# Linear attention computed token-major, with the middle layernorm taken per token from PSUM

**Trace summary.** One profiled execution on the slowest core, in us unless ns is written; L12 is line 12 of the kernel. 1 busy time (PEld: TensorE's weight loads), 2 busy tenths in 40 slices (PEclk: granted clock), 3 DMA queues, 4 the chain that ended last, 5 costly groups with the idle time before them and its releaser, 6 DMA issues.

```text
span 1597.9 us, 19421 instructions; the slowest of 8 cores (1583.8 to 1597.9 us)
## 1 busy us (share of the span) xinstructions
PE 1516.1 (95%) x7136; PEld 689.9 (43%) x7136; DVE 598.2 (37%) x949; ACT 426.5 (27%) x644; POOL 10.4 (1%) x23
## 2 busy tenths in 40 slices
PE   5559999989979999999999999999999999999999
PEld 2224444434434444444444444444444444444444
DVE  4435675347656887778830110110010100101101
ACT  3111221244364443445013022032031130230320
POOL 0000000000000000000000000000000000000000
PEclk9779999999989999999999999999999999999999
DMA  9896635554645534769930121111101202200101
GB/s 299 208 191 146 172 107 104 118 121 109 130 142 174 150 98 133 175 158 225 157 106 7 53 73 34 40 60 40 61 33 53 79 1 59 73 6 35 66 14 40
DMA packets 136123, 161.75 MB, mean 101 GB/s; under 512 B 98272, under 2 KB 98272, under 8 KB 132576
## 3 DMA queue, kind: packets, MB, share of 16 engines
q1 hardware_dynamic: 133296, 137.44, 30.4%
q0 software_dynamic: 2736, 23.07, 8.6%
HBM read 109.12 MB, written 50.33 MB: 100 GB/s over the span
## 4 chain that ended last, share of the span: by engine, by line
PE 87%; DMA 5%; DVE 4%; SPq 2%; issue 1%; ACT 1%; DVEq 0%; ACTq 0%; POOLq 0%
PE psum L304 28%; PE psum L296 25%; PE psum L227 13%; PE psum L249 13%; PE psum L389 4%; DMA w<-w1t 2%; DMA ln<-ln_tm 2%; DMA e_raw<-ln_d 1%; DVE w L818 1%; SPq L869 1%; PE psum L277 1%; PE psum L285 1%; PE psum L268 1%; DVE bn L609 1%; PE psum L258 1%
## 5 line engine op out<-in xcount | busy, mean ns | idle before, releaser
L296 PE MATMUL psum<-l3c,w 128*128 128x512 bf16 x2048 | 443.8, 379 | 2.8 <-ACT h_sb L555 2.8
L304 PE MATMUL psum<-w,h_sb 128*128 128x512 bf16 x2048 | 443.3, 379 | 1.2 <-DVE w L818 1.2
L555 ACT ACTIVATE h_sb<-psum,cf 128x512 bf16<-128x512 f32 x256 | 175.2, 687 | 637.3 <-PE psum L296 637.2
L296 PEld LDWEIGHTS psum<-l3c,w 128*128 128x128 bf16 x2048 | 200.2, 98 | 244.9 <-issue 3.8
L304 PEld LDWEIGHTS psum<-w,h_sb 128*128 128x128 bf16 x2048 | 200.3, 98 | 243.1 <-issue 1.7
L836 DVE TENSOR_TENSOR outc<-psum,x_sb 128x512 f32<-128x512 f32 x64 | 43.7, 691 | 645.1 <-PE psum L304 642.0
L249 PE MATMUL psum<-wk_sb,ln 128*128 128x512 bf16 x512 | 122.1, 395 | 30.1 <-DMA ln<-ln_tm 25.1
L249 PE MATMUL psum<-wv_sb,ln 128*128 128x512 bf16 x512 | 119.6, 389 | 11.4 <-DVE wv_sb L658 7.3
L227 PE MATMUL psum<-ln,wq_sb 128*128 128x512 bf16 x512 | 115.1, 384 | 10.8 <-ACT q_sb L494 10.8
L227 PE MATMUL psum<-ln,wu_sb 128*128 128x512 bf16 x512 | 120.0, 382 | 0.0
L389 PE MATMUL psum<-wo_sb,prod 128*128 128x512 bf16 x512 | 116.5, 379 | 2.0 <-ACT ub L514 1.6
(11 more groups left out here) (72 smaller groups left out, 722.9 us busy)
## 6 DMA issues: line engine op xcount, KB each, us to landing
x_sb<-x_d SPq DMA_DIRECT2D x8, 2048.0 KB, 9.1
out<-outc SPq DMA_DIRECT2D x64, 256.0 KB, 2.1
xr<-x SPq DMA_DIRECT2D x7, 2048.0 KB, 12.1
stage<-wkv SPq DMA_DIRECT2D x8, 1024.0 KB, 15.8
xa<-x SPq DMA_DIRECT2D x4, 2048.0 KB, 18.4
ln_d<-ln_tm SPq DMA_DIRECT2D x8, 1024.0 KB, 13.7
w<-w1t POOLq DMA_DIRECT2D x8, 1024.0 KB, 12.0
x_sb<-x SPq DMA_DIRECT2D x4, 2048.0 KB, 13.8
```

The source lines that it names most:

```text
L296: mm = e.matmul(b, w[:, k * 512 + (jc % 4) * 128:k * 512 + (jc % 4 + 1) * 128], ch(l3c[t % 2], k), start=(k == 0), stop=(k == 7), skip_gro ...
L304: return e.matmul(bank(b), h_sb[:, jc * T + u * 128:jc * T + (u + 1) * 128], w2_sb[jc // 4][:, (jc % 4) * D + hf * 512:(jc % 4) * D + (hf ...
L555: e.activation(h_sb[:, jc * T:(jc + 1) * T], bank(bank_of[("h", t, jc)]), AF.Gelu, bias=b1s[:, jc:jc + 1]).then_inc(a_h, 1)
```

**Timings so far.**

- time, median of 3 runs (lowest to highest): 1599.03 us (1597.91 to 1600.63)
- the profiled execution's own time: 1599.65 us
- its span on the slowest core (all cores): 1597.9 us (1583.8 to 1597.9)
- TensorE matmul busy: 1516.1 us, 95%
- VectorE busy: 598.2 us, 37%
- ScalarE busy: 426.5 us, 27%
- TensorE busy from 576 to 622 us (one tile of the second stage): 45.77 of 46.00 us
- VectorE, ScalarE busy in the same stretch: 36.58 and 21.55 us
- mean busy share of the 16 DMA engines there: 0.44
- granted TensorE clock there, and over the span: 1.00 and 0.982

**Reference program.**

```python
a = layernorm(x)
q, k = relu(a @ Wq + bq), relu(a @ Wk + bk)      # per head
v, u = a @ Wv + bv, a @ Wu + bu
kv   = clip(abs(k.T @ v), 0.01, 100) * sign(k.T @ v)   # 64x64 per head, over all tokens
out  = q @ kv                                    # per head, then heads side by side
out  = layernorm(out) * ln_w + ln_b              # the middle layernorm, over 1024 features
x    = x + (u * out) @ Wo + bo
# second half: x + ffn(layernorm(x)), gelu, 1024 -> 4096 -> 1024,
# with a low-rank term built from rows 1 to 16 of the layernormed x
```

**Modification.** The attention is computed with q as the stationary operand: for 128 tokens at a time, eight matmuls of 128 columns (the block-diagonal kv moves) write 128 tokens by 1024 features into a pair of PSUM banks, 0 and 1 or 2 and 3, which are used in turn. VectorE takes mean and variance per token straight from these banks with batch-norm statistics, ScalarE makes 1/sqrt(variance) for each of the 128 tokens and writes the normalised rows as bf16 to `xh_tm`. One transposing transfer for each 128 tokens turns them to features in `xh`. VectorE then applies `ln_w` and `ln_b` in one operation and multiplies by u in another. The three feature-major matmul groups (attention, mean, sum of squares), the centring subtraction and the squares are gone. The transposing transfers of tile t+1 stand in the SP queue ahead of the load of the first layernorm's tile t+2. Of the block order, only the eight `at` entries per tile leave the turn of banks 4 to 7. The buffers `xh` and `xh_tm` take the places of `xc2` and of two squares and two z buffers; the eighth z buffer is now the third, and is written after the third gate.

The removed helpers `attn`, `mean2`, `stats2`, `square2` and `rstd2` are in the kernel before; this is the core of the diff:

```diff
-            if t == 0:
-                order.append(("at", 0, j))
             order.append(("q", t + 1, j) if t < 7 else ("h", 0, j))
         for c in range(8):
             order.append(("u", t, c))
-            if c >= 2 and t < 7:
-                order.append(("at", t + 1, c - 2))
-        if t < 7:
-            order.append(("at", t + 1, 6))
-            order.append(("at", t + 1, 7))
...
-    sq2 = [at("sq2_%d" % i, T, BF16, W2O + 52 * KB + KB * i) for i in range(2)]
+    xh_tm = at("xh_tm", 4096, BF16, W2O + 48 * KB)
     lnb = at("lnb", 4096, BF16, W2O + 56 * KB)
     q_sb = at("q_sb", 4096, BF16, HO)
-    xc2 = at("xc2", 4096, BF16, HO + 8 * KB)
+    xh = at("xh", 4096, BF16, HO + 8 * KB)
...
+        def attn(t, u):
+
+            n = 4 * t + u
+            if n >= 2:
+                e.wait_ge(a_xh, n - 1)
             e.wait_ge(a_q, 8 * t + 8)
             for k in range(8):
-                mm = e.matmul(bank(0), mk[:, k:k + 1].to_broadcast([128, 128]), ch(q_sb, k),
-                              start=(k == 0), stop=(k == 7), skip_group_check=True)
-            mm.then_inc(p_m2, 1)
-
-        def stats2(t, c):
-            if c == 0 and t:
-                e.wait_ge(a_r2, 2 * t - 1)
-            e.wait_ge(a_s2, 8 * t + c + 1)
-            e.matmul(bank(1), jm[:], sq2[c % 2][:], start=(c == 0), stop=(c == 7),
-                     skip_group_check=True).then_inc(p_s2, 1)
+                mm = e.matmul(bank(2 * (u % 2), k * 128, 128),
+                              q_sb[:, k * T + u * 128:k * T + (u + 1) * 128],
+                              kvbd[:, k * 128:(k + 1) * 128], start=True, stop=True,
+                              skip_group_check=True)
+            mm.then_inc(p_at, 1)
...
-        e.wait_ge(v_kvc, 5)
-        mean2(0)
+        e.wait_ge(v_kvc, 3)
+
+        e.wait_ge(v_k, 64)
         for t in range(NT):
             if t == 0:
                 e.wait_ge(d_l1[1], 16)
@@ -358,28 +343,22 @@
             elif t < 7:
                 e.wait_ge(d_l1[(t + 1) % 2], 16 * ((t + 1) // 2 + 1))
             for j in range(8):
-                if t == 0:
+                if t == 0 and j in (0, 2):
                     attn(0, j)
+                    if j == 0:
+                        attn(0, 1)
+                if t == 0 and j == 3:
+                    attn(0, 3)
                 if t < 7:
                     b = turn("q", t + 1, j)
                     proj(b, wq_sb, ln1[(t + 1) % 2], j).then_inc(p_q, 1)
                 else:
                     ffn1(0, j)
-                if t == 0:
-                    stats2(0, j)
             for c in range(8):
                 b = turn("u", t, c)
                 proj(b, wu_sb, ln1[t % 2], c).then_inc(p_u, 1)
-                if t < 7:
-                    if c == 1:
-                        mean2(t + 1)
-                    if c >= 2:
-                        attn(t + 1, c - 2)
-                    if c >= 4:
-                        stats2(t + 1, c - 4)
-            if t < 7:
-                attn(t + 1, 6)
-                attn(t + 1, 7)
+                if t < 7 and c in (1, 2, 4, 5):
+                    attn(t + 1, (1, 2, 4, 5).index(c))
             for g in range(8):
                 b = turn("o", t, g)
                 u, hf = g // 2, g % 2
@@ -390,8 +369,6 @@
                                   wo_sb[:, k * D + hf * 512:k * D + (hf + 1) * 512],
                                   start=(k == 0), stop=(k == 7), skip_group_check=True)
                 mm.then_inc(p_o, 1)
-                if t < 7 and g < 4:
-                    stats2(t + 1, g + 4)
...
-                e.wait_ge(p_at, 8 * (t - 1) + j + 1)
+                e.wait_ge(p_at, 4 * t)
             e.activation(ch(q_sb, j), bank(bank_of[("q", t, j)]), AF.Relu,
                          bias=bqs[:, j:j + 1]).then_inc(a_q, 1)
 
-        def mean2(t):
-            e.wait_ge(p_m2, t + 1)
-            if t:
-                e.wait_ge(v_at, 8 * t)
-            e.copy(mu2[:], bank(0)).then_inc(a_m2, 1)
-
-        def square2(t, c):
-            e.wait_ge(v_at, 8 * t + c + 1)
-            if 8 * t + c >= 2:
-                e.wait_ge(p_s2, 8 * t + c - 1)
-            e.activation(sq2[c % 2][:], ch(xc2, c), AF.Square).then_inc(a_s2, 1)
+        def rstd2(t, u):
+            n = 4 * t + u
+            e.wait_ge(v_m2, n + 1)
+            if n >= 4:
+                e.wait_ge(a_xh, n - 3)
+            e.activation(rst2[:, u:u + 1], mv2[:, 2 * u + 1:2 * u + 2], AF.Ln,
+                         bias=eps_c).then_inc(a_r2, 1)
+            e.wait_ge(a_r2, 2 * n + 1)
+            e.activation(rst2[:, u:u + 1], rst2[:, u:u + 1], AF.Exp, scale=-0.5).then_inc(a_r2, 1)
+
+        def norm2(t, u):
+            n = 4 * t + u
+            e.wait_ge(v_n2, n + 1)
+            if u == 0 and t:
+                e.wait_ge(d_x2, 64 * t)
+            b = 2 * (u % 2)
+            e.activation(sub(xh_tm, u), psum[:, b * 512:(b + 2) * 512], AF.Identity,
+                         bias=nbt2[:, u:u + 1], scale=rst2[:, u:u + 1]).then_inc(a_xh, 1)
...
-        mean2(0)
+        for u in range(2):
+            rstd2(0, u)
+        for u in range(2):
+            norm2(0, u)
         for t in range(NT):
             if t:
                 rstd3(t - 1)
             for j in range(8):
-                if t == 0:
-                    square2(0, j)
+                if t == 0 and j == 0:
+                    for u in (2, 3):
+                        rstd2(0, u)
+                        norm2(0, u)
                 if t < 7:
                     evict_q(t + 1, j)
                 else:
                     evict_h(0, j)
                 if t and 1 <= j <= 4:
                     norm3(t - 1, j - 1)
-            if t == 0:
-                rstd2(0)
             for c in range(8):
                 evict_u(t, c)
                 if t < 7:
-                    if c == 1:
-                        mean2(t + 1)
-                    if c >= 3:
-                        square2(t + 1, c - 3)
-            if t < 7:
-                for c in (5, 6, 7):
-                    square2(t + 1, c)
-                rstd2(t + 1)
+                    if c in (2, 3):
+                        rstd2(t + 1, c - 2)
+                    if c in (3, 4):
+                        norm2(t + 1, c - 3)
+                    if c in (5, 6):
+                        rstd2(t + 1, c - 3)
+                    if c in (6, 7):
+                        norm2(t + 1, c - 4)
...
-        def center(t, j):
-
-            e.wait_ge(p_at, 8 * t + j + 1)
-            if j == 0:
-                e.wait_ge(a_m2, t + 1)
-                if t:
-                    e.wait_ge(v_z2, 8 * t)
-            e.tensor_sub(ch(xc2, j), bank(bank_of[("at", t, j)]), mu2[:]).then_inc(v_at, 1)
+
+        def sums2(t, u):
+            n = 4 * t + u
+            e.wait_ge(p_at, n + 1)
+            if n >= 4:
+                e.wait_ge(v_m2, n - 3)
+            for hf in (0, 1):
+                e.bn_stats(out=bn2[:, 12 * u + 6 * hf:12 * u + 6 * hf + 6],
+                           in_=bank(2 * (u % 2) + hf)).then_inc(v_b2, 1)
+            e.wait_ge(v_b2, 2 * n + 2)
+            if n >= 4:
+                e.wait_ge(v_n2, n - 3)
+            e.bn_aggr(out=mv2[:, 2 * u:2 * u + 2],
+                      in_=bn2[:, 12 * u:12 * u + 12].rearrange("p (a b) -> p a b", b=6)
+                      ).then_inc(v_m2, 1)
+
+        def shift2(t, u):
+            n = 4 * t + u
+            e.wait_ge(a_r2, 2 * n + 2)
+            if n >= 4:
+                e.wait_ge(a_xh, n - 3)
+            e.scalar_tensor_tensor(nbt2[:, u:u + 1], mv2[:, 2 * u:2 * u + 1], -1.0,
+                                   rst2[:, u:u + 1], ALU.mult, ALU.mult).then_inc(v_n2, 1)
 
         def scaled(t, c):
             if c == 0:
-                e.wait_ge(a_r2, 2 * t + 2)
+                e.wait_ge(d_x2, 64 * t + 64)
                 if t:
                     e.wait_ge(v_pr, 8 * t)
                     e.wait_ge(p_o, 8 * t)
-            e.wait_ge(v_at, 8 * t + c + 1)
-            e.scalar_tensor_tensor(zb[c][:], ch(xc2, c), lnws[:, c:c + 1], rs2[:],
-                                   ALU.mult, ALU.mult).then_inc(v_z2, 1)
+            if c == 7:
+                e.wait_ge(v_pr, 8 * t + 3)
+            e.tensor_scalar(zb[c][:], ch(xh, c), lnws[:, c:c + 1], lnbs[:, c:c + 1],
+                            ALU.mult, ALU.add).then_inc(v_z2, 1)
 
         def gate(t, c):
             n = 8 * t + c
@@ -736,8 +725,7 @@
                 e.wait_ge(v_pr, n)
             e.wait_ge(a_u, n + 1)
             e.wait_ge(v_z2, n + 1)
-            e.scalar_tensor_tensor(ch(prod, c), zb[c][:], lnbs[:, c:c + 1], ub[n % 3][:],
-                                   ALU.add, ALU.mult).then_inc(v_pr, 1)
+            e.tensor_mul(ch(prod, c), zb[c][:], ub[n % 3][:]).then_inc(v_pr, 1)
...
-        for j in range(8):
-            center(0, j)
+        for u in (0, 1):
+            sums2(0, u)
+        for u in (0, 1):
+            shift2(0, u)
+        for u in (2, 3):
```

(80 more changed lines are left out.)

**Forecast.** TensorE was taken as the limit in the eight token tiles. The terms summed as 1599 - 27 - 5 + 8 + 5 + 3 = 1583 us, taken as 1584 us, with a range of 1572 to 1598 us.

**After the run.** The kernel now needs 1.6% more time.

The changed kernel is slower: the ratio to the kernel before is 1.0161, with a 95% interval from 1.0144 to 1.0177. Two of its four timed executions were disturbed and stand outside the ratio; the other two took 1627.17 and 1622.19 us, against 1599.43 us (median) before. The profiled execution took 1627.17 us, its span is 1625.0 us on the slowest core, core 2. The prediction was 1584 us.

What follows compares the result with a forecast made beforehand.

Steps and rivals of the forecast that it cites:

- TensorE's work falls by 27 us: In the eight token tiles, 192 matmul steps removed (41.5 us) and 256 matmuls of 128 columns added (14.4 us).
- Their own waits, 4.9 us, go too: TensorE's waits at the three removed matmul groups, 3.3 + 0.9 + 0.7 = 4.9 us, vanish with them.
- 1 to 1.5 us per tile for the links, about 8 us: Four links per tile, through VectorE and ScalarE to the next PSUM pair and last gate, give back about 8 us.
- In the first tile the q evictions come behind all four links, about 5 us: In the first tile, q evictions standing behind the four links cost about 5 us.
- 3.3 us each to landing, so they hide: Each tile's four transposing transfers, 3.3 us each, hide behind the whole output projection and next q projection.
- They push the ln1 load back, and the 10.8 us wait grows by 3 us: Transposes delay the next ln1 load and low-rank row loads 3 to 4 us; the wq group's wait grows 3 us.
- The way named to the other side: On-chip transposes slow shared transfers: six ln1 loads 5 us late each, links 3 us per tile, about 1610 us; slower: 0.11.

**Why the prediction was wrong.**

The main cause of the measured outcome: the change does take its 27 us off TensorE, but two waits give back more. One is 3.5 us in every tile, because the pairs of PSUM banks and the last gate now hang on a chain through VectorE and ScalarE that is longer than TensorE's work meanwhile. The other stands once, in the first tile: 5 to 26 us depending on the core, where the transposing transfers run beside a 2 MB load of x and the loads of W1. Moving the W1 loads behind the transposes left at most 2.6 us of that wait and took the ratio to the kernel before from 1.0161 to 1.0058. Giving the chain more room (the next tile's first two attention groups one group of the u projection earlier) took it to 1.0086. Both together gave 0.9967 (0.9923 to 1.0011). With plain copies in place of the transposing transfers, the loads where the change has them, the wait of the first tile was 1.8 to 6.1 us on six cores, where the transposes had 13.7 to 22.8 us.

Point by point:

- "TensorE's work falls by 27 us": right. Its matmul busy time fell by 24.9 us, and eight matmuls of 128 columns moved the next group on by 0.44 us (576.36 to 576.80). The Trainium skill, TensorE: Matmul & The Clock Gate, section "Wait — 56ns, not 53.3ns?", gives 55.6 ns from start to start at 128 columns and 215.7 ns at 512, at the full clock; the trace agrees, with 0.45 us for eight and 0.216 us for one.
- "Their own waits, 4.9 us, go too": nearly. The 0.9 us ahead of the first attention group stayed; but 2.0 us of small waits ahead of the output projections, which the sum did not name, went into the longer ones that came in their place.
- "1 to 1.5 us per tile for the links, about 8 us" (a link is the way from the attention matmul over VectorE's statistics and ScalarE's normalisation to the next pair of banks, and to the last gate): the mechanism was right, the size was not. The two waits were 2.24 to 2.59 us in six tiles and 1.30 us in seven (0.34 us in the last), 13.9 + 9.4 = 23.3 us in all on the slowest core. I had left out what the engines' own orders put between the statistics and the normalisation: on VectorE a gate (0.69 us), the eighth scaling (0.54 us) and the next statistics (1.3 + 0.2 us), on ScalarE the next 1/sqrt (0.29 + 0.20 us). With the first two attention groups one u group earlier the 2.24 us vanished and the period fell from 47.09 to 44.8 us.
- "In the first tile the q evictions come behind all four links, about 5 us": right, 1.34 + 3.28 = 4.6 us.
- "3.3 us each to landing, so they hide": this is the step that failed worst. The 3.3 us was the median of 28 transfers, and it hid their longest, 18.9 us. In the first tile the four transposing transfers were 33.8 us from the first issue to the last landing, TensorE waited 25.2 us on that core, and the restart cost more, at the lower clock. The loads were on the page before, and the warning was in its trace: at the start of the first stage four transposing transfers stand beside the casting load of Wq, which GpSimd issued at 60.84. The SP queue and TensorE, from the timeline of the kernel before (core 0):

```profile
65.83 14.20 SPq L869 DMA_TRANSPOSE ln<-ln_tm  x4
```

```profile
97.82 6.35 PE L249 MATMUL psum<-wk_sb,ln 128*128 128x512 bf16 x16 [24.66 <-DMA ln<-ln_tm]
```

  They held the queue for 14.20 us. The last of them landed 18.9 us after its issue at 78.69, by then beside the casting load of Wu (issued at 78.04) and a 2 MB load of x (80.07). TensorE waited 24.66 us for them, and on the eight cores 21.3 to 24.7 us. I read the 25.1 us that the page shows for this group as a thing of the first stage and not as the price of this kind of transfer in company.
- "They push the ln1 load back, and the 10.8 us wait grows by 3 us": the order of size was right. That wait was 11.6 us on the slowest core and 7.2 us in the median of the cores, after 5.9 us; in the kernel with both repairs the median was 10.9 us. The way was the one named: on the slowest core the chain behind this wait runs from the transposes over the ln1 load to a low-rank row load, issued at 443.93 and landed 18.55 us later. TensorE never waited for an ln1 load in the changed kernel.
- The way named to the other side (six ln1 loads 5 us late each, links of 3 us per tile) ended at 1610 us. That was added up too low: with the sum's other terms kept, 1583 - 8 + 24 - 3 + 30 is 1626 us. That this comes near the measured time is luck. Its links were near the truth (24 us against 23.3), its late loads did not occur, and the cause that did occur, a slow set of transfers beside large loads in the first tile, was not named. The measured 1622 to 1627 us lie beyond the 1610.

The span of core 2 is 1592.8 us before and 1625.0 us after, 32.2 us more. The terms of that: matmul work -27.1; old waits gone -6.0; first tile +25.2 and +4.6; links +23.3; the long wait of the q projections 7.0 to 11.6, +4.6; the first h groups +1.2: together +25.8. Matmuls at the lower clock behind waits add about 3.7 us more (7.0 us after, 3.3 us before, on the same core). That leaves about 2.7 us; 1.2 us of them had been lost before tile 0's attention began, and the rest is not placed.

**What to carry to other kernels.**

A transfer is priced by its worst case beside the company that it will have, not by its median: look in the trace before for the same kind of transfer beside the same kind of load, and at its longest time. Work taken off a full engine is only won if the chain that the new form hangs on is shorter than that engine's work meanwhile; add up the other engines' instructions in their own order between the link's two ends, those of other buffers too. In a kernel timed by the slowest of eight cores a rare stall on one core counts in full, so compare the cores, and use their median to see what an edit brings.

**What the runs showed of the hardware.**

Transposing transfers from SBUF to SBUF can crawl beside large loads. With a 2 MB load in the same queue and casting loads of 1 MB in GpSimd's queue, four of them took 33.8 us to land; with either stream moved away they left TensorE a wait of at most 4.7 us. That two streams are always needed is not shown: in the first stage of the kernel before, four of them took 14.20 us to issue beside one casting load of 2 MB (and the last landed 18.9 us after its issue, beside two loads). Meanwhile the engines look full and move little. The kernel after, core 2, and the kernel with plain copies, core 5 (stretch; us, then PE, PEld, DVE, ACT and POOL busy, clock, DMA share, GB/s):

```profile
345.00:360.00 15.00, 8.64 (x52) 4.23 (x50) 0.00 (x0) 2.06 (x3) 0.00 (x0) 0.97 1.20 47
```

```profile
345.00:360.00 15.00, 8.86 (x50) 4.48 (x49) 13.08 (x23) 5.50 (x11) 0.00 (x0) 0.82 0.03 8
```

With the transposes the sixteen engines are recorded busy at a share of 1.20 while they move 47 GB/s; with the copies the loads and the copies are nearly over by 345 us. The Trainium skill, DMA: Bandwidth & Descriptors, section "Queues, rings and completion order", says that each engine takes the queues that have work for it in turn, a packet at a time. The trace agrees in so far as the W1 loads in the other queue slowed together with the transposes, to 20.0 us from 11.5; that this turn-taking is the mechanism was not shown.

The stall is not the same from core to core or from run to run: in one execution the first tile's wait was 5.3 us on one core and 25.8 us on another, and ahead of tile 7, in the kernels with one or both of these loads moved and the rest unchanged, the four transfers held the queue for 13.8 to 19.4 us on most cores but for 21.4 to 39.66 us on one or two of the eight.

A wait can cost more than itself. After the waits of 25.22 us and some of those of 2.24 us, eight matmuls of 512 columns that take 1.89 us at the full clock (2.4 GHz) took 3.52 us and 3.17 to 3.36 us. The granted clock there was 0.50 to 0.56, so most of them ran at half of it (1.2 GHz); after others of 2.24 us it was 1.00.
